# Attention of the second layer: row sums of the probabilities on DVE instead of ACT's accumulators

## The edit

The four exponentials of a step lose their accumulators (`accum_out`) and no longer wait for `inv_ready`. Ahead of the reciprocal DVE adds up the probabilities out of SBUF, in two reductions of 128x256 and 128x512 elements, with a semaphore from the second to the reciprocal.

```diff
--- before.py
+++ after.py
@@ -311,7 +311,7 @@
         probs_t = [k.sb(f"probs_t{b}", [P, 2, 3 * HALF]) for b in range(TURNED)]
         vb = [k.sb(f"vb{b}", [P, 2, 16, D]) for b in range(2)]
         ot = [[k.sb(f"ot{b}{p}", [P, PAIRS, SEQ], F32R) for p in range(2)] for b in range(2)]
-        o_high = k.sem("o_high")
+        o_high, summed = k.sem("o_high"), k.sem("summed")
 
         scores = [k.bank(f"scores{b}", 2) for b in range(2)]
         b_t = [k.bank(f"b_t{b}") for b in range(2)]
@@ -439,13 +439,11 @@
             def exponent(n, hh):
                 hold(act, top_ready, n + 1)
                 hold(act, t_done, 2 * (n - KEPT + 1))
-                hold(act, inv_ready, n - 1)
                 for qb in range(2):
                     cols = slice(qb * HALF, HALF + qb * SEQ)
                     last = nc.scalar.activation(probs[n % KEPT][:, hh, cols],
                                                 scores[n % 2][:, hh * BANK + cols.start:hh * BANK + cols.stop], ACT.Exp,
-                                                bias=top[n % 2][:, qb, hh:hh + 1], scale=1.0,
-                                                accum_out=total[n % 2][:, qb, hh:hh + 1])
+                                                bias=top[n % 2][:, qb, hh:hh + 1], scale=1.0)
                 last.then_inc(exp_ready, 1)
 
             def copy_first(m):
@@ -490,6 +488,10 @@
 
             def invert(n):
                 hold(dve, exp_ready, 2 * (n + 1))
+                kept = probs[n % KEPT]
+                nc.vector.tensor_reduce(total[n % 2][:, 0, :], kept[:, :, 0:HALF], AX.X, ALU.add)
+                nc.vector.tensor_reduce(total[n % 2][:, 1, :], kept[:, :, HALF:3 * HALF], AX.X, ALU.add).then_inc(summed, 1)
+                hold(dve, summed, n + 1)
                 hold(dve, probs_ready, n - 1)
                 nc.vector.reciprocal(inv[n % 2][:, :, :], total[n % 2][:, :, :]).then_inc(inv_ready, 1)
```

## The computation

```python
def _L1_attn_ref(x_q, w_q, w_k, w_v, w_o):
    q = jnp.einsum('ntc,hdc->nhtd', x_q, w_q)
    k = jnp.einsum('ntc,hdc->nhtd', x_q, w_k)
    v = jnp.einsum('ntc,hdc->nhtd', x_q, w_v)
    a = jnp.einsum('nhtd,nhsd->nhts', q, k) / math.sqrt(q.shape[3])
    ...
    a = jnp.where(causal_forbidden[None, None], -jnp.inf, a)
    a = jax.nn.softmax(a, axis=3)
    y = jnp.einsum('nhts,nhsd->nthd', a, v).reshape(a.shape[0], t, -1)
    return y @ w_o

x = _layernorm(x + _L1_attn_ref(x, L1_attn_w_q, L1_attn_w_k, L1_attn_w_v, L1_attn_w_o), axis=-1)
```

## Where the time went without the edit

| | |
|---|---|
| time, median of 3 runs | 4372.15 us (4370.5 to 4373.39) |
| the profiled execution: its time, and its span | 4371.88 us, 4370.1 us |
| second layer's attention, first to last score work | 756 to 1856 us, 256 steps |
| PE, busy in the whole span | 3945.5 us (90%) |
| DVE, busy in the whole span | 2538.8 us (58%) |
| ACT, busy in the whole span | 2401.6 us (55%) |
| POOL, busy in the whole span | 1230.8 us (28%) |
| exponentials, L445 (x1024) | 423.9 us busy, mean 428 ns |
| their accumulator reads, L445 (x1024) | 219.9 us busy, mean 215 ns |
| reciprocals, L494 (x256) | 45.6 us busy, mean 178 ns |
| row maxima, L487 and L488 (x256 each) | median 418 and 680 ns |

### One profiled run, no edit

How to read it: one execution, slowest core, us unless ns; L and a number is a source line. 1 busy time by engine, 2 the same in 40 slices (tenths; PEclk the granted TensorE clock), 3 DMA queues, 4 the chain that set the end, 5 groups by cost and what they waited for, 6 DMA issues and landing times. The chain is left out here.

```text
span 4370.1 us, 83699 instructions
## 1 busy us (share of the span) xinstructions
PE 3945.5 (90%) x29915; PEld 3021.6 (69%) x30073; DVE 2538.8 (58%) x4316; ACT 2401.6 (55%) x5300; POOL 1230.8 (28%) x1307
## 2 busy tenths in 40 slices
PE   5999976999999999968799995999979999999968
PEld 4766643777777777734677773788858888888844
DVE  4666554555555555543566664545445777777756
ACT  3555544666666666655355554554544555555534
POOL 2322200433334333400233330000004555555500
PEclk9999987999999999989899997999988999999989
DMA  4444300000000000000688871000000000000000
GB/s 132 127 127 124 94 7 29 1 2 1 1 2 1 1 1 1 1 10 11 169 196 195 198 173 42 1 1 1 1 22 1 1 1 2 1 2 1 1 6 39
DMA packets 201335, 188.84 MB, mean 43 GB/s; under 512 B 37641, under 2 KB 196952, under 8 KB 200298
## 3 DMA queue, kind: packets, MB, share of 16 engines
q1 hardware_dynamic: 164704, 163.64, 13.8%
q10 hardware_dynamic: 36240, 19.94, 2.3%
HBM read 104.71 MB, written 63.96 MB: 39 GB/s over the span
## 5 line engine op out<-in xcount | busy, mean ns | idle before, releaser
L445 ACT ACTIVATE l1a_probs<-l1a_scores,l1a_top 128x128 f32<-128x128 f32 (+1 forms) x1024 | 423.9, 428 | 6.0 <-DVE l1a_top L488 5.9
L1946 ACT ACTIVATE l2a_pt<-l2a_s_t 128x512 f32<-128x512 f32 x384 | 224.3, 606 | 238.9 <-PE l2a_s_t L1815 224.2
L541 POOL TENSOR_TENSOR l1a_probs<-l1a_probs,l1a_inv 128x256 f32<-128x256 f32 x256 | 157.2, 614 | 683.2 <-DVE l1a_inv L494 683.2
L1946 ACT ACTIVATE l0a_pt<-l0a_s_t 128x512 f32<-128x512 f32 x384 | 226.9, 602 | 209.3 <-PE l0a_s_t L1815 154.6
L437 ACT ACTIVATE l1a_qk<-l1a_b_p 128x512 f32<-128x512 f32 x256 | 153.0, 598 | 304.5 <-PE l1a_b_p L356 304.5
L1574 POOL TENSOR_TENSOR l3a_raw<-l3a_raw,l3a_rms 128x1024 f32<-128x1024 f32 x64 | 184.8, 2906 | 390.1 <-DVE l3a_rms L1457 390.1
L543 POOL TENSOR_TENSOR l1a_probs<-l1a_probs,l1a_inv 128x512 f32<-128x512 f32 x256 | 266.7, 1042 | 0.0
L2128 POOL TENSOR_SCALAR_AFFINE_SELECT l2a_pt<-l2a_pt 128x512 f32<-128x512 f32 x256 | 164.1, 641 | 349.7 <-ACT l2a_pt L1946 349.4
L1569 POOL TENSOR_TENSOR l3a_sq<-l3a_raw 128x1024 f32<-128x1024 f32 x128 | 239.7, 1893 | 5.7 <-ACT l3a_raw L1382 5.7
L389 PE MATMUL l1a_scores<-l1a_qk 64*128 64x128 f32 (+1 forms) x2048 | 237.8, 351 | 0.0
L404 PE MATMUL l1a_b_o<-l1a_probs_t,l1a_vb 128*64 128x256 f32 (+1 forms) x2048 | 223.0, 338 | 4.0 <-DVE l1a_ot L507 3.4
(11 more groups left out here) (366 smaller groups left out, 10421.6 us busy)
## 6 DMA issues: line engine op xcount, KB each, us to landing
l2a_dqk<-l2a_qk SPq DMA_DIRECT2D x64, 512.0 KB, 4.0
l2a_qz<-l2a_dqk SPq DMA_DIRECT2D x192, 128.0 KB, 3.9
l2a_kz<-l2a_dqk SPq DMA_DIRECT2D x96, 256.0 KB, 5.5
l0a_qz<-l0a_dq SPq DMA_DIRECT2D x128, 96.0 KB
l0a_kz<-l0a_dk SPq DMA_DIRECT2D x32, 384.0 KB
l0a_dq<-l0a_qk SPq DMA_DIRECT2D x32, 256.0 KB, 2.2
l0a_dk<-l0a_qk SPq DMA_DIRECT2D x32, 256.0 KB, 2.5
l2a_o_c<-l2a_o_raw ACTq DMA_DIRECT2D x128, 64.0 KB, 4.0
```

What stands on the lines that cost most here:

```text
L445: last = nc.scalar.activation(probs[n % KEPT][:, hh, cols], scores[n % 2][:, hh * BANK + cols.start:hh * BANK + cols.stop], ACT.Exp, bias= ...
L541: nc.gpsimd.tensor_tensor(kept[:, :, 0:HALF], kept[:, :, 0:HALF], scale[:, 0, :].unsqueeze(2).to_broadcast([P, 2, HALF]), ALU.mult)
L1946: nc.scalar.activation(pt[m % PT][:, u, :, :], s_t[n % 2][:, :].rearrange("p (h t) -> p h t", h=4), ACT.Exp, scale=a.scale).then_inc(exp_r ...
```

## Measured

Change in run time: +2.2%.

The changed kernel takes 4471.81 us (median of 4 runs, 4463.35 to 4473.48) against 4371.32 us for the kernel before: 1.0224 times the time, 95% interval 1.0211 to 1.0237. It is slower by 100 us.

What follows compares the result with a forecast made beforehand. The prediction took TensorE to bound the stage; a loop of about 4.05 us against its 3.44 would make it stand about 3.1 us per batch, 98 us over 32 batches, giving 4470 us, range 4430 to 4500.

Steps and rivals of the forecast that it cites:

- TensorE bounds the stage, so what is taken off ACT shortens nothing.: In this attention stage, TensorE is busy 1081.86 of 1100 us, so work taken off ACT shortens nothing by itself.
- The reads of the accumulators are worth 0.36 us of the loop, not their busy time.: In the exponentials on ACT, four accumulator reads taken out save about 0.36 us of the loop, an estimate.
- Two sums and the semaphore cost 1.08 us.: On DVE ahead of the reciprocal, two reductions shaped like the maxima add about 1.0 us, 1.08 with the semaphore, estimates.
- The loop becomes about 4.05 us.: In a step without V work, the DVE and ACT loop grows from 3.43 to about 4.05 us, against TensorE's 3.44.
- the 0.20 us from the maxima to the first exponential: Between DVE's maxima and ACT's first exponential, 0.20 us counted as part of the 3.43 us loop.
- In the first slot without V work the loop starts 0.7 us late: In a run without V work: 0.7 us late, about 0.6 lost in each of four steps, 0.15 more with x: 3.2 us.
- The output projection and the V slots let the loop catch up.: After the steps without V work, the projection's 3.10 us and V slots longer than 4.05 us let the loop catch up.
- 98 us in all.: Over the attention's 32 batches, TensorE stands for about 3.1 us per batch, which gives 98 us.
- Nothing else of the kernel is touched.: Outside the DVE and ACT loop and the TensorE waits it causes, the change touches nothing else of the kernel.

## Review

### Why the prediction was right

The main cause of the measured 100 us: DVE and ACT pass each step around a loop (reciprocal, next step's maxima, exponentials, reciprocal) in which nothing overlaps, and the sums were put inside it. Where no V is projected the loop grew from 3.43 to 3.95 us, past TensorE's 3.44 us per step, and TensorE then stands waiting until DVE has emptied the bank `b_o`. The number that shows it: with the very same instructions, but the next maxima and the copies out of `b_o` placed ahead of the sums in DVE's list, the kernel took 4371.21 us against 4471.81, at nearly the same busy time of DVE (2778.7 and 2783.2 us). That the way through ACT is part of the loop shows in another run: with the accumulators back on the exponentials and the sums kept, the loop took 4.31 us and the kernel 4549.34.

Point by point:

- *TensorE bounds the stage, so what is taken off ACT shortens nothing.* Right: with the exponentials alone changed and the sums left out, the kernel took 4371.03 us, 0.9997 times the time of before (0.9985 to 1.0009). ACT is 79 us less busy in the changed kernel (2401.6 to 2322.9) and in the kernel before it had been waiting for TensorE anyway (300.9 us of the stage ahead of its copy of Q and K).
- *The reads of the accumulators are worth 0.36 us of the loop, not their busy time.* Right. From the first exponential to the sums it is 1.77 us (1324.14 to 1325.91) where it had been 2.13 to the reciprocal. With the accumulators put back beside the sums the loop was 4.31 us, 0.36 more than 3.95. The page lists 219.9 us busy for 1024 such reads, 0.215 us each; 0.36 over four is 0.09 us each, because the next instruction starts before the read ends.
- *Two sums and the semaphore cost 1.08 us.* They cost 1.04 (1325.91 to 1326.95).
- *The loop becomes about 4.05 us.* It is 3.95; this step missed by a term. The prediction's own terms add up to 4.15 (1.10, 0.20, 1.77, 1.08), of which it took off 0.1 without a word; measured they are 1.10, 0.04, 1.77 and 1.04. The mis-sized term is the 0.20 us from the maxima to the first exponential: it was not a delay of the loop but ACT still at its copy of Q and K; once ACT waits for the maxima, it starts 0.04 us after their end. So the work in the loop before was about 3.27 us (1.10, 0.04 and 2.13, an estimate), and 0.16 us of its 3.43 was slack that TensorE's pace left. The change had this slack to use up in each step, but the prediction took all of the 3.43 us for work of the loop.
- *In the first slot without V work the loop starts 0.7 us late, then loses 0.6 in each of four steps and 0.15 more in the one where DVE also splits the input x of the next batch: 3.2 us, about 3.1 of which TensorE stands waiting.* The start is late by 0.68: from the first exponential to the reciprocal it is 2.81 us there (1312.09 to 1314.90), and it was 2.13. The four steps take 16.00 us (1314.90 to 1330.90) and took 13.75 (1307.12 to 1320.87): 2.25 lost, not 2.55. That is 0.51 in a plain step and 0.20 more in the one with x (3.95 and 4.15 us). Together 2.93, and the waits of TensorE in that batch are 2.85 us, against 0.20.
- *The output projection and the V slots let the loop catch up.* Right: batch after batch TensorE meets the same four waits, three ahead of the product of the probabilities with V and one ahead of the output projection (97 and 32 times over 32 batches), and none in the V slots that follow; only the last batches, behind which no V is projected, differ.
- *98 us in all.* From output projection to output projection it is 37.43 us on average (808.68 to 1856.73 us, 28 batches) against 34.56 (804.44 to 1841.19, 30 batches): 2.87 us more, and 92 us for 32 batches. The waits account for all of it: by TensorE's starts, the scores' to those of the product with V, it is 1.25, 1.56 and 1.37 us in the three slots with a wait where it was 0.85, and 1.96 where it was 0.73 ahead of the output projection, 2.86 us more together. The loss grows with the length of the loop: with the smaller sum left out the loop was 3.63 us and the time 4410.42; with both sums 3.95 and 4471.81; with the accumulators too 4.31 and 4549.34, of which about 25 us were TensorE's clock.
- *Nothing else of the kernel is touched.* Right for the instructions. The matmuls of this attention, first to last, took 95.3 us more (1125.8 to 1221.1 us); the rest of the 100.0 (spans 4370.1 and 4470.1 us) is 5.0 us in the part behind them (2504.1 to 2509.1 us). That part has the same instructions in all six traces, and it took 2497.5 to 2512.5 us: least in the trace in which TensorE's clock stood at its lower level for the shortest time there (255.1 us), most in the one in which it did for the longest (300.8). So these 5.0 us are differences from run to run, and the nearness of 4470 to 4471.81 is partly luck: the loop's share was forecast about 6 us too large, and about as much came from elsewhere.

The Trainium skill, in "VectorE: DVE Perf Modes", section "The TRN2 errata — SBUF-src ops pay a fixed extra latency per instruction", has 58 cycles ahead of the elements for a source in SBUF and 120 for one in PSUM, at 0.96 GHz; an estimate from it is 65 ns less for each sum out of SBUF than for a maximum out of PSUM. The traces do not agree: the sums took 420 and 676 ns, the maxima of the same shapes 418 and 680. The same section adds that its row for VectorE under-predicts a single operation and that the measured fixed term, for a source in SBUF, is about 150 cycles. With that the trace agrees: 420 ns less 256 elements at 0.96 GHz leaves 153 ns, 147 cycles, and the maximum out of PSUM leaves 151 ns (both are estimates with the page's clock). That the prediction sized the sums by the maxima was thus sound.

### What to carry to other kernels

Engines that work fixed lists in order form loops across each other. Before work is moved to an idler engine, follow the chain from one of its instructions through the other engines back to the same instruction of the next step, and compare its length with the pace of the engine that bounds the stage: DVE was 58% busy, and 1.04 us of new work per step still cost 2.87 us per batch of eight steps. In this kernel the same work came for nothing once the next step's head of the chain went first (4371.21 us). And what an instruction is worth depends on whether its loop sets the pace: taking the accumulator reads off ACT gave nothing back while TensorE set it (4371.03 us), and putting them back cost 77.5 us once the loop did.

### What the runs showed of the hardware

- A read of an ACT accumulator is 0.215 us long by its record but costs 0.09 us by its effect on the next start, and four of them lengthened the loop by 0.36 us (3.95 to 4.31).
- Reductions of fp32 on DVE took the same time out of SBUF as out of PSUM (420 and 418 ns for 128x256 elements, 676 and 680 for 128x512).
- Waits of about a microsecond on TensorE can cost more than themselves: with the sums and the accumulators both in, the longest wait ahead of the output projection was 1.45 us in nearly every batch, and in 18 of 32 batches the 24 matmuls behind it took 4.62 to 4.64 us in place of 3.12 to 3.15. In three of the slow ones, each taken as a window, the granted clock was 0.64 on average. In the changed kernel, with the same 1.45 us but shorter waits before, one of 32 did, behind a wait of 2.03 us.
- With the same instructions, the part of the kernel behind this attention took 2497.5 to 2512.5 us in six traces, longer where TensorE stood longer at the lower clock (255.1 to 300.8 us).
